# The logits of seven groups of tokens move from one bank of PSUM to another

## The chip, the cores and the metric

The kernel runs on one core of a Trainium2 chip. The metric is the device time of one execution in microseconds (us). The core's engines work side by side, each through its own queue in order: TensorE (PE; its weight loads are PEld), VectorE (DVE), ScalarE (ACT), GpSimd (POOL) and SyncE (SP), which issues most transfers. They wait for each other by semaphores.

## The reference, cut to what matters

The input x holds 16 sequences of 256 tokens of 128 numbers. Three layers follow each other, each on the normalised x and each added to x:

```python
x = x + 0.5 * ffn(layernorm(x))      # first: 8 experts, the 2 best of each token count
x = x + attention(layernorm(x))      # 16 heads of 4, over the 256 tokens of a sequence
x = x + 0.5 * ffn(layernorm(x))      # second, with the same experts
```

Both ffn layers choose the two experts of a token by `logits = xt @ gate_w.T + gate_b` and `top_k(logits, 2)`, weight the experts' outputs by a softmax over the two, and add them.

## The kernel before

PSUM, where TensorE writes its results, has eight banks (0 to 7) of 512 numbers in each of 128 partitions; the kernel indexes it as `ps[:, bank, column]`.

**Routing.** The tokens are cut into groups of 512: groups 0 to 7 are the input of the first ffn, 8 to 15 (the same tokens after attention) that of the second. The router takes a group through these parts. `pe_transpose` turns the normalised rows into bank `BANK[g]`, and ACT copies them to SBUF (`act_xT`). `pe_logits` (lines 354 to 361) writes the 32 columns of logits into bank `LOGITS[g]`: one product for the bias (line 357), four for the tiles of 128 tokens (line 360; the trace shows eight matmuls for the four). On DVE `dve_best` finds the largest logits (line 373), `dve_index` their indices (line 382), `dve_pick` the counts per expert (lines 415 to 426). `pe_positions` (lines 428 to 443) writes the running positions into columns 64 to 95 of `BANK[g]`; DVE reads them, and POOL sends the rows to memory, ordered by expert. For groups 8 to 14 `BANK` is 6 and `LOGITS` is 7; for group 15 both are 7.

**Attention.** It runs in steps s = 0 to 18, each of 16 slots k (`run_steps`, and one function per engine: `pe_step`, `act_step`, `dve_step`, `pool_step`, `sp_step`). Step s works on several sequences at once. In every slot PE issues two matmuls for the columns of sequence s-2 (`pe_cols`, line 1035), which ACT turns into exponentials (`act_exp`, line 1169), and two for the rows of sequence s (`pe_rows`, line 1051), of which DVE takes the maxima (`dve_max`, line 1351). Columns alternate between banks 3 and 4 and rows between banks 0, 1 and 2, so PE can be one or two slots ahead of ACT and two or three ahead of DVE. Products with the values (`pe_values`, line 1066) go to bank 5. The two remaining banks are shared by everything else:

- bank 6, `MISC_A`: positions, turned rows of a group, transposed x (`xT`), `otok0`, and `project` (the projections of a sequence, slot 15), in this order within a step;
- bank 7, `MISC_B`: `mT` (the transposed maxima, slot 2), logits (slot 3), `otok1` (slot 6), `oTs` (slot 9), `out` (slot 11), and `cols` (slot 15) where a part of the routing ends. `otok0` and `otok1` are the transposed outputs of attention (`pe_otok`, line 1106), in slots 13 and 6.

**What sets the order.** Slots and order are written out by hand: `AT` has the slot of each use, `USES` the order in a bank. Before a use of a shared bank `misc_free` (lines 1009 to 1014) makes PE wait until the use before it in that bank has been read. That wait is for the whole bank, although the columns may differ. The table of semaphores for it is in `misc_uses` (lines 989 to 1007): mT is free when ACT has copied it (`act_mT`, line 1188, in slot 3 behind that slot's exponential), logits when DVE has found the indices (`index_done`, line 382), `project` when DVE has formed the remainder of the projection (`dve_rem`, line 1342, in slot 0 of the step after), `otok0` and `otok1` when DVE has normalised them (line 1373).

**Groups in attention.** `turn` (lines 980 to 983) gives each of the groups 8 to 14 a pair of steps. The group is turned in slot 9 of the step s = 5, 7, ..., 17, and its logits come in slot 3 of the step after it, s = 6, 8, ..., 18 (seven steps), its positions in slot 8 of the same step. Group 15 is routed in the second ffn, by other code.

**The maxima's way.** The maxima of sequence s-1 are transposed into bank 7 in slot 2 of step s, copied by ACT, and sent by SP with four transfers into the operands (`sp_max`, line 1464) behind the twelve transfers of the operands of sequence s+1 (lines 1450 to 1457), which wait for a transfer of the pieces of the projection (line 1434). The first columns of step s+1 wait for the landing of those four (`m_in`).

Of the kernel before, what the change touches and what calls it, by code (L numbers as in the profile page):

```python
# [24 lines left out]
GROUPS = TOKENS // T  # L25
# [82 lines left out]
def wait(eng, sem, value):  # L108

    if value > 0:  # L110
        eng.wait_ge(sem, value)
# [79 lines left out]
def router(nc, c, xs, const, b_table, ps, x_rows):  # L191
# [2 lines left out]

    BANK = tuple(6 if g % 2 and g < EARLY else 7 for g in range(GROUPS)) + (6,) * (GROUPS - 1) + (7,)

    LOGITS = BANK[:GROUPS] + (7,) * GROUPS
    COLS_BANK = (0,) + (7,) * (PARTS - 1)

    COLS_BEFORE = (0, GROUPS - 1, GROUPS, 2 * GROUPS - 1)  # L200
# [3 lines left out]
    def sb(n, shape, dt=F32):  # L204
        return c.enter_context(nc.sbuf_tensor(f"route_{n}", shape, dt))
# [7 lines left out]
    xT = sb("xT", [P, T])  # L213
# [20 lines left out]
    own, cols = sb("own", [P, LISTED], BF16), sb("cols", [P, PARTS, 2 * CH, LISTED])  # L234
# [119 lines left out]
    def pe_logits(pe, g):  # L354

        pe.wait_ge(xT_done, g + 1)
        pe.matmul(ps[:, LOGITS[g], 0:TG * E], const["ident"][:], const["gb"][:].unsqueeze(1).broadcast_to([P, TG, E]),
                  start=True, stop=False)
        for t in range(TG):
            mm = pe.matmul(ps[:, LOGITS[g], t * E:(t + 1) * E], xT[:, t * P:(t + 1) * P], const["gw"][:], start=False, stop=(t == TG - 1))  # L360
        mm.then_inc(logits_ready, 1)
# [5 lines left out]
    def dve_best(dve, g):  # L367
        dve.wait_ge(logits_ready, g + 1)
        logits = ps[:, LOGITS[g], 0:TG * E].rearrange("p (t e) -> p t e", e=E)
        wait(dve, index_done, g)  # L370
# [8 lines left out]
    def dve_index(dve, g):  # L379
        logits = ps[:, LOGITS[g], 0:TG * E].rearrange("p (t e) -> p t e", e=E)  # L380
        for t in range(TG):
            i = nc.vector.max_index(top_i[:, t, :], top[:, t, :], logits[:, t, :])
        i.then_inc(index_done, 1)
        dve.wait_ge(index_done, g + 1)
        nc.vector.tensor_copy(top_f[:], top_i[:, :, 0:2]).then_inc(topf_done, 1)
# [523 lines left out]
def attention(nc, c, xs, ident, identb, wqk, wv, wo, bo_sb,  # L909
# [9 lines left out]
    SBK, O, MISC_A, MISC_B = (3, 4), 5, 6, 7  # L919
    SA = (0, 1, 2)  # L920
    HH = NH // 2
    def sb(n, shape, dt=F32):
        return c.enter_context(nc.sbuf_tensor(f"attn_{n}", shape, dt))
# [14 lines left out]
    xT = sb("xT", [HALF, S])  # L938
# [26 lines left out]
    def valid(b):  # L965
        return 0 <= b < NB

    def run_steps(eng, step):
        for s in range(NB + 3):
# [3 lines left out]

    AT = dict(turned=9, xT=11, otok0=13, project=15, mT=2, otok1=6, oTs=9, out=11, values3=1, values0=5,
              logits=UR + 3, positions=UR + 8, cols=UR + 15)
    USES = {MISC_A: ("positions", "turned", "xT", "otok0", "project"), MISC_B: ("mT", "logits", "otok1", "oTs", "out", "cols")}
    BATCH = dict(project=2, xT=2, mT=-1, otok1=-3, oTs=-3, out=-3, otok0=-2)
    ROUTE = 5

    def turn(s, k):  # L980

        g, odd = divmod(s - ROUTE, 2)
        return (g, odd * UR + k) if 0 <= g < GROUPS - 1 else (g, None)
# [5 lines left out]
    def misc_uses(s, bank):  # L989

        if s < 0:
            return [(name, [(semaphore, s + 3)]) for name, semaphore in (("xT", xT_done), ("project", rem_done))
                    if bank == MISC_B]
        uses = []
        for name in USES[bank]:
            if name in BATCH:
                b = s + BATCH[name]
                semaphore = dict(project=rem_done, xT=xT_done, otok0=norm_done, mT=mT_copied, otok1=norm_done,
                                 oTs=oTs_copied, out=x_updated)[name]
                value = dict(otok0=2 * b + 1, otok1=2 * b + 2).get(name, b + 1)  # L1000
                if valid(b):
                    uses.append((name, [(semaphore, value)]))
            else:
                g, u = turn(s, AT[name] % UR)
                if u == AT[name] and (name != "cols" or ends_part(GROUPS + g)):
                    uses.append((name, route["through"](name, GROUPS + g)))
        return uses

    def misc_free(eng, s, bank, name):
        before = [u for i in range(-2, s) for u in misc_uses(i, bank)]  # L1010
        before += itertools.takewhile(lambda u: u[0] != name, misc_uses(s, bank))
        first_free = [(blocks["y_copied"], LAST if bank == MISC_A else blocks["shared_until"]), (route["cols_done"], SECOND)]
        for semaphore, value in before[-1][1] if before else first_free:
            wait(eng, semaphore, value)
# [12 lines left out]
    def pe_cols(pe, b, sl, h, kc):  # L1027
        n = NH * b + h
        if kc == 0:
            if h == 0:  # L1030
                wait(pe, m_in, 64 * (b + 1))
            if not first(n, 2):
                wait(pe, exp_done, n - 1)
        r, at = divmod(h, HH)
        mm = pe.matmul(ps[:, SBK[h % 2], kc * S:(kc + 1) * S], half(ka[sl], r)[:, at, kc * P:(kc + 1) * P],  # L1035
                       half(qa[sl], r)[:, at, :], start=True, stop=True, tile_position=(r * P // 2, 0))
        if kc:
            mm.then_inc(cols_ready, 1)

    def pe_rows(pe, b, sl, k, j):  # L1040
        pair, qc = row_unit(k)
        n = UR * b + k
        if j == 0:
            if k == 0:
                wait(pe, ops_in, 16 * 12 * (b + 1))
                if first(b, 4):
                    wait(pe, ones_in, 32 * (b + 1))
            if not first(n, len(SA)):
                wait(pe, max_done, n - len(SA) + 1)
        r, at = divmod(2 * pair + j, HH)  # L1050
        mm = pe.matmul(ps[:, SA[n % len(SA)], j * S:(j + 1) * S], half(qa[sl], r)[:, at, qc * P:(qc + 1) * P],  # L1051
                       half(ka[sl], r)[:, at, :], start=True, stop=True, tile_position=(r * P // 2, 0))
        if j:
            mm.then_inc(rows_ready, 1)
# [17 lines left out]
    def pe_xT(pe, b):  # L1072
        wait(pe, xn_ready, b + 1)
        bank = misc_bank("xT", b)
        misc_free(pe, b - BATCH["xT"], bank, "xT")
        for j in range(2):
            mm = pe.transpose(ps[0:HALF, bank, j * P:(j + 1) * P], xn[:, j], ident[:])
        mm.then_inc(xT_ready, 1)

    def pe_mT(pe, b):  # L1080
        wait(pe, m_ready, b + 1)
        misc_free(pe, b - BATCH["mT"], MISC_B, "mT")
        for qc in range(2):
            mm = pe.transpose(ps[:, MISC_B, qc * HALF:(qc + 1) * HALF].bitcast(BF16),
                              mp[:, qc].rearrange("p a h -> p (a h)"), identb[:])
        mm.then_inc(mT_ready, 1)
# [37 lines left out]
    def pe_step(pe, s, sl):  # L1124
        for k in range(UR):
            for i in range(2):
                if valid(s - 2):
                    pe_cols(pe, s - 2, (sl - 2) % 4, k, i)
                if valid(s):
                    pe_rows(pe, s, sl, k, i)  # L1130
            if k == AT["mT"] and valid(s - 1):
                pe_mT(pe, s - 1)
            if k == AT["xT"] and valid(s + 2):
                pe_xT(pe, s + 2)
            if k == AT["otok1"] and valid(s - 3):
                pe_otok(pe, s - 3, 1)
            if k == AT["oTs"] and valid(s - 3):
                pe_oTs(pe, s - 3)
            if k == AT["out"] and valid(s - 3):
                pe_out(pe, s - 3)  # L1140
            if k == AT["otok0"] and valid(s - 2):
                pe_otok(pe, s - 2, 0)
            if k == AT["project"] and valid(s + 2):
                pe_project(pe, s + 2)
            for kc in range(2):
                if k - kc == AT["values3"] and valid(s - 3):
                    pe_values(pe, s - 3, 3, kc)
                if k - kc - AT["values0"] in (0, NJ, 2 * NJ) and valid(s - 2):
                    pe_values(pe, s - 2, (k - kc - AT["values0"]) // NJ, kc)
            g, u = turn(s, k)  # L1150
            if u == AT["turned"]:
                misc_free(pe, s, MISC_A, "turned")
                route["pe_transpose"](pe, GROUPS + g)
            if u == AT["logits"]:
                misc_free(pe, s, MISC_B, "logits")
                route["pe_logits"](pe, GROUPS + g)
            if u == AT["positions"]:
                misc_free(pe, s, MISC_A, "positions")
                route["pe_positions"](pe, GROUPS + g)
            if u == AT["cols"] and ends_part(GROUPS + g):  # L1160
                misc_free(pe, s, MISC_B, "cols")
                route["pe_cols"](pe, PARTS - 2)
# [402 lines left out]
    def sp(sp):  # L1565
        for s in range(NB + 3):
# [4 lines left out]
                pe=pe, act=act, pool=pool, dve=dve, sp=sp)  # L1571
# [425 lines left out]
```

## Time and profile before

| | |
|---|---|
| time, median of 3 runs | 677.22 us (676.42 to 680.09) |
| profiled execution, span from first to last instruction | 785.4 us |
| time of the profiled execution outside that span | not on the page |
| PE busy | 604.5 us, 77% of the span |
| DVE busy | 419.4 us, 53% |
| ACT busy | 362.7 us, 46% |
| mean granted TensorE clock | 0.847 |

In the rows below times are in microseconds from the span's start. A row of a timeline reads: start, duration, engine, line, operation, output<-inputs, forms, count, and in brackets the idle time of that engine just before and who ended it. "issue" stands for idle time that ended with nothing that the profile shows. The profiled execution is longer than the timed ones, so a duration of a row is not at once one of the timed runs.

### The profile page before, as it was taken

The page shows a single profiled execution, that of the slowest core. Times are in us where ns is not written, and L with a number is a line of the kernel's source. Part 1 is how long each engine was busy: PE and PEld are TensorE (multiplying, and loading weights), DVE is VectorE, ACT ScalarE, POOL GpSimd, SP SyncE. Part 2 cuts the span into 40 slices and gives each one's busy share as a digit, 9 for nine tenths or more (in the row PEclk, how much of TensorE's full clock was granted, in tenths as well). Part 3 has the DMA queues.
Part 4 walks back from the last instruction along what each step waited for, and adds up shares of the span by engine and source line. Part 5 has one row for each costly group of instructions (what it writes and reads, how often), then busy time and mean ns, then how long its engine had stood idle before and what let it go on. Part 6 is the DMA issues. An engine that isn't in the chain of part 4 may idle for free.

```text
span 785.4 us, 14606 instructions
## 1 busy us (share of the span) xinstructions
PE 604.5 (77%) x4465; PEld 401.6 (51%) x4465; DVE 419.4 (53%) x1578; ACT 362.7 (46%) x867; POOL 372.2 (47%) x458
## 2 busy tenths in 40 slices
PE   4147887779999777987786978887996777999950
PEld 3136776669988233333333424332323666888740
DVE  6536342613333877777776767767413533443425
ACT  1113232225554157675756666656552434454530
POOL 3863522870140664466666564513222465555550
PEclk9998887889999569898989788978655798999985
DMA  8555324356552221122111211110030244455419
GB/s 285 178 161 164 123 86 143 124 150 217 175 167 88 71 63 53 47 60 61 51 56 57 58 55 45 57 44 23 15 96 8 94 149 154 160 162 166 135 62 321
DMA packets 66155, 86.02 MB, mean 110 GB/s; under 512 B 11424, under 2 KB 46976, under 8 KB 66080
## 3 DMA queue, kind: packets, MB, share of 16 engines
q1 hardware_dynamic: 53312, 63.29, 25.1%
q0 software_dynamic: 8640, 17.97, 7.6%
q10 hardware_dynamic: 4128, 3.83, 1.4%
q8 instruction: 37, 0.61, 0.3%
q14 instruction: 38, 0.31, 0.1%
HBM read 31.85 MB, written 30.56 MB: 79 GB/s over the span
## 4 chain that ended last, share of the span: by engine, by line
PE 53%; issue 14%; DVE 7%; another core or an unknown queue 7%; ACT 7%; SPq 5%; DMA 3%; POOL 3%; ACTq 0%; POOLq 0%; DVEq 0%
PE ps L722 18%; PE ps L736 9%; PE ps L1035 7%; PE ps L1066 6%; ACT attn_pt L1169 3%; PE ps L1106 2%; PE ps L711 2%; SPq L1450 2%; SPq L1454 1%; PE ps L1051 1%; PE ps L360 1%; PE ps L737 1%; DMA second_y<-y_tokens 1%; POOL y_tokens L829 1%
## 5 line engine op out<-in xcount | busy, mean ns | idle before, releaser
L1351 DVE TENSOR_REDUCE attn_nm<-ps 128x2 f32<-128x512 f32 x256 | 169.1, 685 | 60.5 <-PE ps L1051 50.2
L1169 ACT ACTIVATE attn_pt<-ps 128x512 f32<-128x512 f32 x256 | 147.0, 594 | 107.2 <-PE ps L1035 93.1
L793 DVE SCALAR_TENSOR_TENSOR experts_act<-ps,route_cols,experts_silu 128x256 f32<-128x256 f32 x170 | 79.6, 482 | 199.4 <-ACT experts_silu L757 144.8
L722 PE MATMUL ps<-experts_xT,experts_w 128*128 128x256 f32 x680 | 181.4, 414 | 0.4 <-ACT experts_xT L763 0.4
L468 POOL DMA_INDIRECT x_rows<-route_xn,route_rows x128 | 125.1, 977 | 111.0 <-DVE route_rows L452 75.5
L722 PEld LDWEIGHTS ps<-experts_xT,experts_w 128*128 128x128 f32 x680 | 133.7, 207 | 18.8 <-ACT experts_xT L763 0.8
L1035 PE MATMUL ps<-attn_qa,attn_ka 64*128 64x256 bf16 x512 | 107.8, 312 | 43.1 <-ACT attn_pt L1169 22.7
L736 PE MATMUL ps<-w_table,experts_act 128*128 x680 | 109.2, 300 | 41.2 <-ACT experts_y_tokens L769 22.1
L757 ACT ACTIVATE experts_silu<-ps,route_cols 128x256 f32<-128x256 f32 x170 | 78.1, 477 | 99.0 <-PE ps L722 70.1
L736 PEld LDWEIGHTS ps<-w_table,experts_act 128*128 128x128 f32 x680 | 96.9, 205 | 46.2 <-issue 44.5
L1051 PE MATMUL ps<-attn_ka,attn_qa 64*128 64x256 bf16 x512 | 106.2, 310 | 6.0 <-DMA attn_qa<-kq_pieces 3.1
L829 POOL DMA_INDIRECT y_tokens<-experts_y_tokens,experts_to x78 | 74.7, 957 | 64.9 <-ACT experts_y_tokens L774 46.7
L1035 PEld LDWEIGHTS ps<-attn_qa,attn_ka 64*128 64x128 bf16 x512 | 35.7, 101 | 129.1 <-ACT attn_pt L1169 71.8
L1066 PE MATMUL ps<-attn_pt,attn_va 128*5 128x256 f32 x1024 | 94.9, 449 | 3.0 <-ACT attn_oT L1207 2.1
L1259 POOL DMA_INDIRECT attn_yg<-y_rows,route_y_at x64 | 62.9, 983 | 16.3 <-issue 15.1
L1051 PEld LDWEIGHTS ps<-attn_ka,attn_qa 64*128 64x128 bf16 x512 | 36.1, 100 | 17.2 <-DVE attn_nm L1351 9.9
L774 ACT ACTIVATE experts_y_tokens<-ps,experts_weight 128x128 f32<-128x128 f32 x78 | 24.6, 372 | 40.5 <-remote 24.7
L1274 POOL TENSOR_TENSOR attn_rstd<-attn_vare,neg_half 128x2 f32<-128x2 f32 x16 | 11.6, 725 | 63.4 <-DVE attn_vare L1336 62.8
L763 ACT ACTIVATE experts_xT<-ps 128x256 f32<-128x256 f32 x85 | 32.7, 384 | 19.4 <-remote 9.1
L711 PE MATMUL ps<-ident,experts_x 128*128 128x128 f32 x170 | 34.3, 286 | 9.1 <-issue 6.9
L300 POOL TENSOR_TENSOR route_rstd<-route_vare,neg_half 128x4 f32<-128x4 f32 x16 | 16.7, 1045 | 49.9 <-DVE route_vare L295 49.2
L737 PE MATMUL ps<-b_table,chosen 128*128 128x128 bf16 x170 | 38.8, 228 | 0.0
(173 smaller groups left out, 709.3 us busy)
## 6 DMA issues: line engine op xcount, KB each, us to landing
experts_w<-w_table SPq DMA_DIRECT2D x85, 256.0 KB
experts_x<-x_rows SPq DMA_DIRECT2D x85, 132.0 KB
y_rows<-experts_y_tokens SPq DMA_DIRECT2D x46, 128.0 KB, 1.8
x_rows<-no_rows SPq DMA_DIRECT2D x24, 132.0 KB
kq_pieces<-attn_kqp SPq DMA_DIRECT2D x16, 192.0 KB
x_rows<-route_xn,route_rows POOLq DMA_INDIRECT x128
second_y<-y_tokens SPq DMA_DIRECT2D x8, 256.0 KB, 7.0
second_y<-y_tokens ACTq DMA_DIRECT2D x8, 256.0 KB, 7.7
```

The costliest lines, as they stand in the source:

```text
L468: nc.gpsimd.indirect_dma_start(out=x_rows[REGION_OF[group_part(g)] % 2][:, :], out_offset=to, in_=xn[:, g % RX, t, :], in_offset=None).the ...
L722: mm = pe.matmul(ps[:, q % 2 * 2 + k, w * SLOTS:(w + 1) * SLOTS], m["w"][:, q % WR, at + k * P:at + (k + 1) * P], m["xT"][:, q % 2], start ...
L736: pe.matmul(o, m["act"][:, q % 2, k, i * P:(i + 1) * P], of_expert(w2_table, e, k * P, P), start=(k == 0), stop=False)
L757: nc.scalar.activation(m["silu"][:, q % 2, k], ps[:, q % 2 * 2 + k, 0:SLOTS], ACT.Silu, bias=route["col"](part, at, k)).then_inc(silu_done, 1)
L793: nc.vector.scalar_tensor_tensor(out=m["act"][:, q % 2, k], in0=ps[:, q % 2 * 2 + k, SLOTS:2 * SLOTS], scalar=route["col"](part, at, CH + ...
L829: nc.gpsimd.indirect_dma_start(out=y_tokens[:, :], out_offset=to, in_=m["y_tokens"][:, q % YR, i, :], in_offset=None).then_inc(y_sent[q % ...
L1035: mm = pe.matmul(ps[:, SBK[h % 2], kc * S:(kc + 1) * S], half(ka[sl], r)[:, at, kc * P:(kc + 1) * P], half(qa[sl], r)[:, at, :], start=Tru ...
L1051: mm = pe.matmul(ps[:, SA[n % len(SA)], j * S:(j + 1) * S], half(qa[sl], r)[:, at, qc * P:(qc + 1) * P], half(ka[sl], r)[:, at, :], start= ...
L1066: mm = pe.matmul(ps[32 * j:32 * j + DH + 1, O, (g % 2) * S:(g % 2 + 1) * S], va[b % VR][:, kc, NJ * g + j, :], pt[:, g % 2, j, kc * S:(kc ...
L1169: nc.scalar.activation(pt[:, g % 2, j, :], ps[:, SBK[h % 2], :], ACT.Exp, scale=SCALE).then_inc(exp_done, 1)
L1259: nc.gpsimd.indirect_dma_start(out=yg[:, b % YG, t, r, :], out_offset=None, in_=y_rows[region][:, :], in_offset=route["y_offset"](2 * b + ...
L1351: nc.vector.tensor_reduce(nm[:, qc, 2 * pair:2 * pair + 2], ps[:, SA[(UR * b + k) % len(SA)], :].rearrange("p (j t) -> p j t", t=S), AX.X, ...
```

## The change

The list of banks for the logits becomes the list for the positions, the use `logits` moves from the order of bank 7 to the head of the order of bank 6, and the wait in front of the logits asks for bank 6. Nothing else is edited; the instructions of all engines stay the same in number and order.

```diff
-    LOGITS = BANK[:GROUPS] + (7,) * GROUPS
+    LOGITS = BANK
...
-    USES = {MISC_A: ("positions", "turned", "xT", "otok0", "project"), MISC_B: ("mT", "logits", "otok1", "oTs", "out", "cols")}
+    USES = {MISC_A: ("logits", "positions", "turned", "xT", "otok0", "project"), MISC_B: ("mT", "otok1", "oTs", "out", "cols")}
...
             if u == AT["logits"]:
-                misc_free(pe, s, MISC_B, "logits")
+                misc_free(pe, s, MISC_A, "logits")
                 route["pe_logits"](pe, GROUPS + g)
```

Since `misc_free` looks up the use before, four waits of PE follow from the new order. The logits wait for the `project` of the step before (`rem_done`; in step 18, where there is none, for `otok0` of step 17) in place of `mT` of the same step (`mT_copied`). `otok1` waits for `mT` of the same step in place of the logits (`index_done`). The positions wait for the logits (`index_done`) in place of `project`. For group 15, 7 stays 7.

## Rows read from the trace of the kernel before

**Rows 1.** The page's first line: length of the profiled execution.
```profile
span 785.4 us, 14606 instructions
```

**Rows 2.** Stretch of the routed steps: us, busy time by engine, granted clock, DMA.
```profile
349.00:557.00 208.00, 165.28 (x1622) 71.54 (x1614) 147.54 (x468) 130.82 (x285) 108.72 (x141) 0.84 0.17 49
```

**Rows 3.** Waits of PE, 340 to 600 us: total, times, longest.
```profile
PE ps L1035 <- ACT attn_pt L1169: 19.8, 21, 2.5
...
PE ps L357 <- ACT attn_mT L1188: 5.6, 6, 0.9
...
PE ps L1106 <- DVE route_top_i L382: 2.8, 3, 1.4
```

**Rows 4.** Chain that ended last, step 10: start, length, work.
```profile
434.29 0.37 ACT attn_mT L1188
...
434.70 0.64 PE ps L357 x2
```

**Rows 5.** Timeline of step 8.
```profile
388.84 0.43 DVE L1342 TENSOR_TENSOR attn_rem<-ps,attn_kqp 128x256 f32<-128x256 f32 x1 [0.18 <-issue]
...
390.56 1.96 ACT L1169 ACTIVATE attn_pt<-ps 128x512 f32<-128x512 f32 x3
...
391.50 0.28 PE L1035 MATMUL ps<-attn_qa,attn_ka 64*128 64x256 bf16 x1
...
392.43 0.36 ACT L1188 ACTIVATE attn_mT<-ps 32x256 bf16<-32x256 bf16 x1
392.69 0.57 ACT L1207 ACTIVATE attn_oT<-ps 128x512 f32<-128x512 f32 x1
...
392.84 0.41 PE L357 MATMUL ps<-gate_b_sb,ident 128*128 128x32 f32 x2 [0.94 <-ACT attn_mT L1188]
...
393.08 1.04 PE L360 MATMUL ps<-gate_w_sb,route_xT 128*128 128x8 f32 x8
...
394.54 0.60 ACT L1169 ACTIVATE attn_pt<-ps 128x512 f32<-128x512 f32 x1 [1.27 <-PE ps L1035]
...
396.34 0.16 DVE L382 FIND_INDEX8 route_top_i<-route_top,ps 128x8 uint32<-128x8 f32 x1
...
396.65 1.09 PE L1106 MATMUL ps<-ident,attn_oT 128*128 128x128 f32 x4 [0.81 <-DVE route_top_i L382]
```

**Rows 6.** Timeline of step 10, PE: logits, and the transposes of otok1.
```profile
435.15 1.85 PE L360 MATMUL ps<-gate_w_sb,route_xT 128*128 128x8 f32 x8
...
439.41 1.11 PE L1106 MATMUL ps<-ident,attn_oT 128*128 128x128 f32 x4
```

**Rows 7.** Timeline of step 18: otok1 on PE, and DVE around it.
```profile
597.42 1.09 PE L1106 MATMUL ps<-ident,attn_oT 128*128 128x128 f32 x4 [1.35 <-DVE route_top_i L382]
...
598.38 0.17 DVE L426 TENSOR_TENSOR route_run<-route_run,route_gained 128x8 bf16<-128x8 bf16 x1
...
598.54 0.26 DVE L1369 RECIPROCAL attn_rsum<-ps 128x16 f32<-128x16 f32 x1
```

**Rows 8.** Issues of the maxima's transfers in step 8, first columns of step 9.
```profile
401.18 2.69 SPq L1464 DMA_DIRECT2D attn_qa<-attn_mT  x4
...
407.69 0.38 PE L1035 MATMUL ps<-attn_qa,attn_ka 64*128 64x256 bf16 x2
```

**Rows 9.** The same, steps 10 and 11.
```profile
444.75 2.71 SPq L1464 DMA_DIRECT2D attn_qa<-attn_mT  x4
...
449.69 0.27 PE L1035 MATMUL ps<-attn_qa,attn_ka 64*128 64x256 bf16 x1
```

**Rows 10.** Landing of such transfers, in the chain that ended last.
```profile
296.36 1.86 DMA attn_qa<-attn_mT
```

**Rows 11.** Stretches as in Rows 2: logits of step 8, stretches from the logits stall of steps 10 and 12.
```profile
392.80:394.10 1.30, 1.26 (x12) 1.25 (x14) 0.62 (x3) 0.46 (x1) 0.96 (x1) 1.00 0.41 109
...
432.50:442.80 10.30, 9.36 (x69) 4.60 (x63) 7.88 (x39) 4.46 (x11) 5.40 (x8) 0.50 0.22 60
...
476.90:483.70 6.80, 6.73 (x44) 3.73 (x44) 4.83 (x31) 2.27 (x6) 1.15 (x3) 0.50 0.17 45
```

## The prediction, before the changed kernel was seen

> **What bounds the kernel now.** I read the page first, for the length of the profiled execution: 785.4 us [rows 1]. Then the busy time by stretch, to see whether an engine is full in the routed steps of attention, the only place that the change touches. In 208 us PE is busy 165.28, DVE 147.54, ACT 130.82 and POOL 108.72 [rows 2]: none is full, so a step's length is set by who waits for whom. So I read the waits of PE in that stretch. The largest is the columns' for the exponentials (19.8 us in 21 times), which is the ordinary ring PE to ACT to PE. Two of the smaller ones are those that the change edits: the logits' first product behind ACT's copy of the maxima, 5.6 us in 6 times, none over 0.9, and the transposes of otok1 behind DVE's indices, 2.8 us in 3 times [rows 3]. Last I asked whether the first of these is on the chain that ended last. In step 10 it is: the copy of the maxima, then the logits [rows 4].
>
> The reader should see the stall whole in step 8. PE issues the columns and rows of slot 3 from 391.50. ACT runs three exponentials from 390.56 without a break, to 392.52, and only behind the last of them the copy of the maxima, at 392.43 (rows of one engine overlap a little), for 0.36 us. PE has nothing to do for 0.94 us until that ends, and starts the logits at 392.84. Because the queue is in order, the columns of slot 4 stand behind the logits, and ACT, done with its next copy at 393.26 (392.69 + 0.57), in turn is idle for 1.27 us until 394.54 [rows 5]. The stall is thus paid by both engines of the ring.
>
> **The change, part by part.** No instruction is added or removed, no transfer is moved past another, and SP's, POOL's, ACT's and DVE's queues keep their order. Only four waits of PE change.
>
> *Logits no longer wait for the copy of the maxima.* This takes 6 stalls of 0.94 us: 6 x 0.94 = 5.64, as the sum of the waits says [rows 3, 5]. There are six and not seven, because in step 18 no maxima are transposed. Bounds for each: nothing, if the time is given back before the step ends; 0.94, if all of it stays, and I take 0.94, because what comes next is not in the way. ACT had been idle 1.27 us for just these columns and takes 0.94 of that [rows 5]; DVE's next work in its queue is the search in these logits, and moves along.
>
> *Their new wait is for the remainder of the projection.* DVE ends it at 389.27 (388.84 + 0.43), and PE comes to the logits after the group of 391.50 [rows 5]: over 2 us to spare. Also, it stands on DVE ahead of the step's first maximum, which PE's rows of slot 3 need anyway. So I cost it at 0; without that cover PE would stand in front of the logits again, with all columns behind it, and the ceiling is the 0.94 that it replaces. In step 18 the logits follow otok0 of the step before, normalised some slots earlier; 0 too.
>
> *otok1 no longer waits for the indices.* DVE ends these at 396.50 (396.34 + 0.16) in step 8, and PE, idle for 0.81, starts the transposes at 396.65 [rows 5]. Of the three such waits the one in step 18 is 1.35 [rows 7], so 2.8 - 0.81 - 1.35 leaves about 0.65 for the third, in step 6 [rows 3]. What is late next? In step 18, DVE: it works on the group's counts until 598.55 and takes up otok1 at 598.54, whenever PE has written it [rows 7], so 1.35 is worth 0 there. In steps 6 and 8 PE's later slots need maxima that are a slot or more old, so I take both in full: 0.65 + 0.81 = 1.46. Bounds: 0 and 2.8. In step 10 there is no such wait now, since PE, on a slower clock, reaches otok1 at 439.41 after the indices [rows 6].
>
> *otok1's wait for the maxima's copy and the positions' wait for the indices* cost 0: the first is over some 4 us earlier in step 8 (392.79 against 396.65, rows 5), and the positions already need counts that DVE makes from the indices.
>
> *What ends the step next.* The columns of the next step wait for the maxima's transfers. Their issue begins behind twelve others that the stall does not hold up. In step 8 it ends at 403.87 (401.18 + 2.69); with 1.86 us for the landing [rows 10] that is 405.7, against columns at 407.69 [rows 8]: 2.0 us of room, more than the 0.94 + 0.81 that step 8 gains. Step 10 is the tight one: 447.46 + 1.86 = 449.32 against 449.69 [rows 9], 0.4 of room, so of its 0.94 us 0.54 is given back. Steps 6, 12 and 14 show the pattern of step 8, and behind step 16 the columns come much later.
>
> *Sum:* 5.64 + 1.46 - 0.54 = 6.56 us of the profiled 785.4. The profiled execution is 108 us longer than the median of 677.22, and no row says where; of its own time outside the span the page says nothing. I carry the 6.56 over as it is, because the stall is made of durations of ACT (what is left of an exponential, and a copy), not of PE's clock; scaled by 677/785 it would be 5.7. So 677.22 - 6.56 = 670.7 us. Its own range is 668.5 to 673.
>
> *TensorE's clock.* The granted clock is 1.00 (2.4 GHz) over the logits of step 8, and 0.50 (1.2 GHz) from 432.5, as PE stands in the stall of step 10, for 10.3 us, and again from the stall of step 12 for 6.8 us [rows 11]. Eight logits matmuls took 1.04 us at the one level and 1.85 at the other [rows 5, 6]. The Trainium skill ("TensorE: Matmul & The Clock Gate", Part 1) says that the gate follows how busy the array has lately been, so less idle time keeps it open; by that rule the change would gain more than the stalls themselves. The fall at 432.5 agrees with it [rows 11]. The first rival prices such a gain from the rows alone.
>
> **The rivals.**
>
> *A. The clock stays up as well.* In steps 10, 12 and 14 the fall comes with the stall. If it does not come, the eight matmuls save 0.81 each time, and the bias products and the slots behind them at least as much. Taking 1.0 for each of three steps: 6.56 + 3.0 = 9.6, so 667.6. For it: the fall at 432.5 stands in the stall [rows 11]. Against it: in step 8 the clock was still up over the logits although the stall was the same, so the idle time elsewhere in the step counts too.
>
> *B. The room is gone in the timed runs.* These are 108 us shorter, and if the steps are shorter while the transfers take what they take, the maxima's landing ends each step, as in step 10. Then a step gives 0 to 0.4 us; five steps and the 0.94 of step 16 (no transfer close behind it) make 0.9 to 2.9, in the middle 1.9: 675.3. For it: rows 9, and that no engine is full. Against it: 2.0 us of room in step 8 [rows 8]. That the new wait of the logits replaces the old one ends in the same place.
>
> *C. Slower: the clock falls more often.* PE, sooner at its next wait, idles in one longer piece there and is set to 1.2 GHz in stretches where it now runs at 2.4. A stretch like that of step 12 has 6.73 us of busy PE [rows 11]; at (1.85 - 1.04)/1.85 = 44% it costs 3.0 us. Four more of them cost 12 and leave 12 - 6.56 = 5.4 us more: 682.7. It decides from the third such stretch on. For it: steps 10 and 12 each have one already [rows 11]. Against it: the change only removes idle time from PE's queue.
>
> **How the numbers follow.** Forecast (about 670.7) 0.50, A 0.12, B 0.24, C 0.09; 0.05 is left for mixtures, spread evenly over no change and slower or faster. A measurement of this kernel tells about 0.5%, 3.4 us, from no change. Faster by more than that are the forecast and A, 0.61 with a share of the rest; B is within it, 0.28 with its share; slower 0.11. The range reaches down past A to 666.5 and up past B's middle to 676.5; C and the best end of A are left out.
>
> **What would show it.** In the changed kernel the wait of line 357 for the copy of the maxima is gone from PE's list, and no wait for the remainder (line 1342) has come in its place; the logits start within 0.2 us of the end of slot 3's columns; ACT's idle time before the exponential of slot 4 in step 8 goes from 1.27 to about 0.3; the wait of line 1106 for line 382 is gone; step 18 is as long as before. The prediction is wrong if the steps 6 to 16 start as far apart as now though the stalls are gone (B: PE then waits at slot 0 for the maxima's transfers), or if stretches at 0.5 of the clock grow by more than two (C).

## The result, and the profile after

The changed kernel takes 663.49 us (median of 6 runs, 662.25 to 666.57). The kernel before took 676.31 (median of 6). The ratio is 0.987, 95% interval 0.982 to 0.991. On the chip of the second set of experiments the same pair came out at 662.48 and 676.85, ratio 0.978 (0.973 to 0.984). Ratios here leave out runs more than 1.5% above the fastest of their kernel. The kernel is 9 to 15 us faster by these two ratios, and 12.8 and 14.4 by the medians (0.981 and 0.979, the first just outside its interval), where 6.56 was forecast. The forecast's own ratio, 0.990, lies inside the first interval and outside the second, and the median of 663.49 is below the 666.5 at which the prediction's range ends. The direction was as predicted, and the stalls are gone. How much that brings was not, and that is what the experiments are about.

The page of the changed kernel: the span, the busy time of each engine, and the granted clock in 40 slices.

```profile
span 661.1 us, 14606 instructions
...
PE 550.3 (83%) x4465; PEld 374.5 (57%) x4465; DVE 417.8 (63%) x1578; ACT 367.4 (56%) x867; POOL 373.7 (57%) x458
...
PEclk9999999999998579799898989989996999999985
```

The span of [rows 1], 785.4 us, can't be set against this. Profiled once more (the first experiment), the kernel before has a span of 674.3 us at a mean clock of 0.91. It is that second profile which is used as "before" from here on. Its waits of PE in the routed steps, 290 to 480 us (total, times, longest; the sixth stall, in step 16, ends at 480.30 and is not in it):

```profile
PE ps L1035 <- ACT attn_pt L1169: 10.6, 21, 1.8
PE ps L357 <- ACT attn_mT L1188: 4.7, 5, 0.9
PE ps L1106 <- DVE route_top_i L382: 3.1, 4, 0.9
PE ps L1035 <- DMA attn_qa<-attn_mT: 2.9, 3, 2.1
...
PE ps L1051 <- DVE attn_nm L1351: 0.2, 1, 0.2
```

The same of the changed kernel. The second and third rows of before, which answer to [rows 3], are gone. The rows' own wait for DVE's maxima (L1051) has grown from 0.2 to 3.4 us.

```profile
PE ps L1035 <- ACT attn_pt L1169: 11.8, 23, 1.9
PE ps L1051 <- DVE attn_nm L1351: 3.4, 10, 0.5
PE ps L1035 <- DMA attn_qa<-attn_mT: 2.7, 3, 1.9
```

Step 8 of the changed kernel, which answers to [rows 5]:

```profile
335.30 0.27 PE L1035 MATMUL ps<-attn_qa,attn_ka 64*128 64x256 bf16 x1
335.50 0.41 PE L357 MATMUL ps<-gate_b_sb,ident 128*128 128x32 f32 x2
...
336.10 0.36 ACT L1188 ACTIVATE attn_mT<-ps 32x256 bf16<-32x256 bf16 x1
...
337.20 0.60 ACT L1169 ACTIVATE attn_pt<-ps 128x512 f32<-128x512 f32 x1 [0.27 <-PE ps L1035]
...
338.18 0.66 PE L1106 MATMUL ps<-ident,attn_oT 128*128 128x128 f32 x4
...
338.78 0.16 DVE L382 FIND_INDEX8 route_top_i<-route_top,ps 128x8 uint32<-128x8 f32 x1
```

The logits start 0.20 us after the last column of slot 3 starts, and 0.60 before the start of the copy for which they used to wait. ACT's idle time before the next exponential is 0.27 instead of 1.27. otok1 runs before the indices are done.

The clock in the two traces is the surprise. Here are the stretches behind the logits of steps 6, 8, 12, 14 and 16 of the kernel before: length, busy time of PE, PEld, DVE, ACT and POOL, granted clock, share of DMA, GB/s. The logits of these steps started at 301.11, 339.07, 410.88, 449.02 and 480.30.

```profile
304.00:310.80 6.80, 6.08 (x47) 2.15 (x51) 5.68 (x28) 3.27 (x8) 3.65 (x6) 0.50 0.24 77
341.60:348.40 6.80, 6.03 (x47) 2.04 (x43) 5.94 (x30) 3.66 (x8) 3.29 (x6) 0.50 0.23 74
413.30:420.10 6.80, 6.15 (x47) 2.10 (x47) 6.05 (x32) 3.75 (x8) 1.17 (x4) 0.50 0.17 51
450.80:457.60 6.80, 6.55 (x69) 2.27 (x68) 6.56 (x30) 4.22 (x9) 0.53 (x1) 0.75 0.17 51
481.50:491.70 10.20, 9.79 (x67) 3.38 (x66) 6.50 (x43) 4.61 (x10) 2.99 (x3) 0.50 0.06 16
```

And the same stretches behind the logits in the changed kernel. All run at 1.00, and PE gets through more instructions in each.

```profile
300.00:306.80 6.80, 6.12 (x72) 3.17 (x71) 6.49 (x35) 4.81 (x11) 4.75 (x8) 1.00 0.25 71
338.00:344.80 6.80, 6.01 (x66) 2.52 (x62) 6.53 (x33) 4.97 (x12) 4.57 (x7) 1.00 0.28 74
406.00:412.80 6.80, 6.01 (x72) 2.62 (x75) 6.52 (x38) 4.82 (x12) 1.15 (x3) 1.00 0.18 57
442.00:448.80 6.80, 6.17 (x78) 2.52 (x79) 6.37 (x34) 4.50 (x10) 0.00 (x0) 1.00 0.15 45
472.00:482.00 10.00, 9.10 (x98) 3.63 (x96) 8.53 (x56) 7.36 (x16) 4.08 (x5) 1.00 0.10 30
```

So in five of the six steps with the stall the clock went from 2.4 to 1.2 GHz within 3 us of it, for 34 us together (half of the fourth stretch is at 2.4).

How far apart the steps are shows where the time went. Each number is the time from a step's first maximum on DVE (line 1351) to that of the next; the last column is from the last maximum of step 15 to the last update of attention (line 1382). "Stall filled" is experiment e5, below, and "after (second)" the changed kernel profiled again (e4).

```
                 0 to 5    6     7     8     9     10    11    12    13    14   behind 15
before (second)   95.1   18.74 19.22 18.59 17.57 17.15 18.47 18.56 17.96 17.94   41.0
stall filled      96.4   17.18 18.86 17.17 18.46 17.16 18.87 17.15 16.55 17.04   38.7
after             95.8   16.23 18.48 16.27 18.40 16.15 18.89 16.14 17.56 16.75   35.9
after (second)    95.8   16.17 17.68 16.86 17.37 17.48 19.28 16.55 17.45 16.77   35.9
```

The even steps, those with logits, lose 9.4 us together (91.0 to 81.5), and 7.2 by the second profile of the changed kernel (83.8). The odd ones hardly change (73.2, then 73.3 and 71.8). Behind step 15, where step 16 has its logits, 5.1 us go in both. In the first profile a stall of 0.94 that leaves takes 2.3 to 2.5 us off a step, except in steps 10 and 14, where it takes 1.0 and 1.2. (In the second, steps 8, 10 and 12 are 0.4 to 1.3 longer than in the first, so one step of one profile is no exact price.) Step 10 is the one with no fall of the clock behind it, and in step 14 the fall lasts half as long.

### The profile page after: what moved, and what is told of

It is laid out like the page before. It is cut to its first block, busy times and chain, and to the rows that moved or that the text cites. A ratio compares the mean times of both kernels' runs of the same rounds, so it can differ in the third digit from the quotient of the medians.

```text
span 661.1 us, 14606 instructions
## 1 busy us (share of the span) xinstructions
PE 550.3 (83%) x4465; PEld 374.5 (57%) x4465; DVE 417.8 (63%) x1578; ACT 367.4 (56%) x867; POOL 373.7 (57%) x458
## 4 chain that ended last, share of the span: by engine, by line
PE 44%; DVE 11%; POOL 11%; issue 11%; SPq 11%; DMA 6%; ACT 5%; POOLq 0%; ACTq 0%; DVEq 0%
PE ps L722 19%; PE ps L736 9%; DVE attn_nm L1351 4%; PE ps L1066 3%; PE ps L1035 3%; POOL x_rows L468 3%; PE ps L711 2%; SPq L1450 2%; DMA experts_x<-x_rows 2%; POOL attn_yg L1259 2%; SPq L851 2%; SPq L1454 2%; POOL route_rstd L300 1%; ACT attn_pt L1169 1%; DMA attn_qa<-attn_mT 1%
## 5 line engine op out<-in xcount | busy, mean ns | idle before, releaser
L722 PE MATMUL ps<-experts_xT,experts_w 128*128 128x256 f32 x680 | 168.6, 392 | 0.0
L722 PEld LDWEIGHTS ps<-experts_xT,experts_w 128*128 128x128 f32 x680 | 124.9, 194 | 14.7
L1035 PE MATMUL ps<-attn_qa,attn_ka 64*128 64x256 bf16 x512 | 100.5, 287 | 26.8 <-ACT attn_pt L1169 17.1
L757 ACT ACTIVATE experts_silu<-ps,route_cols 128x256 f32<-128x256 f32 x170 | 80.2, 473 | 74.3 <-PE ps L722 71.8
L1051 PE MATMUL ps<-attn_ka,attn_qa 64*128 64x256 bf16 x512 | 102.0, 297 | 9.5 <-DVE attn_nm L1351 6.7
L736 PE MATMUL ps<-w_table,experts_act 128*128 x680 | 99.7, 283 | 1.0 <-ACT experts_y_tokens L769 0.7
L736 PEld LDWEIGHTS ps<-w_table,experts_act 128*128 128x128 f32 x680 | 89.7, 192 | 3.0 <-issue 1.7
L1066 PE MATMUL ps<-attn_pt,attn_va 128*5 128x256 f32 x1024 | 83.7, 401 | 2.4 <-ACT attn_oT L1207 1.5
L1051 PEld LDWEIGHTS ps<-attn_ka,attn_qa 64*128 64x128 bf16 x512 | 34.0, 98 | 24.1 <-DVE attn_nm L1351 17.9
L1289 POOL TENSOR_TENSOR attn_kqp<-attn_rem,attn_kqp 128x256 bf16<-128x256 f32 x16 | 10.8, 676 | 48.9 <-ACT attn_kqp L1217 48.6
L711 PEld LDWEIGHTS ps<-ident,experts_x 128*128 128x128 f32 x170 | 23.9, 146 | 23.2 <-DMA experts_x<-x_rows 13.2
```

The source lines that it names most:

```text
L722: mm = pe.matmul(ps[:, q % 2 * 2 + k, w * SLOTS:(w + 1) * SLOTS], m["w"][:, q % WR, at + k * P:at + (k + 1) * P], m["xT"][:, q % 2], start ...
L736: pe.matmul(o, m["act"][:, q % 2, k, i * P:(i + 1) * P], of_expert(w2_table, e, k * P, P), start=(k == 0), stop=False)
L757: nc.scalar.activation(m["silu"][:, q % 2, k], ps[:, q % 2 * 2 + k, 0:SLOTS], ACT.Silu, bias=route["col"](part, at, k)).then_inc(silu_done, 1)
L1066: mm = pe.matmul(ps[32 * j:32 * j + DH + 1, O, (g % 2) * S:(g % 2 + 1) * S], va[b % VR][:, kc, NJ * g + j, :], pt[:, g % 2, j, kc * S:(kc ...
```

## The experiments

**The kernel before, once more.**

> The kernel before, unchanged, profiled a second time. Its profiled execution of 785 us was 108 us longer than its timed runs, that of the changed kernel 661 us. If that execution was an outlier, this one is near 675 us and its routed steps of attention are some 2 us shorter than 20; the stall of 0.94 us ahead of the logits and waits of 0.7 to 0.9 us of the transposes of otok1 for the indices are then there in all six steps. If profiling itself slows this kernel, it is near 785 us again. The time is that of before, ratio 1.00.

675.67 us, ratio 1.002 (0.998 to 1.006), span 674.3. The long profile of [rows 1] was one execution, not the kernel: no timed run of the kernel before, on any of the chips, is above 685.63.

**Which of the waits counts: each put back alone, and both.** The bank stays changed in all three; only PE's waits are put back.

```diff
             if u == AT["logits"]:
                 misc_free(pe, s, MISC_A, "logits")
+                if valid(s - 1):
+                    wait(pe, mT_copied, s)            # e1 and e3
...
             if k == AT["otok1"] and valid(s - 3):
+                g, u = turn(s, AT["logits"] % UR)
+                if u == AT["logits"]:
+                    for semaphore, value in route["through"]("logits", GROUPS + g):
+                        wait(pe, semaphore, value)      # e2 and e3
                 pe_otok(pe, s - 3, 1)
```

> The changed kernel, with the logits made to wait for the copy of the transposed maxima again (bank 6 stays). Theory (the gain is the sum of two waits of PE, the copy's the larger): six stalls of 0.94 us come back, 5 to 8 us slower than the changed kernel, so 668 to 671 us. Rival (only the copy's wait counted): all of the gain is gone, 673 to 677. Rival (the gain came from the clock or from the bank, not from the waits): within 2 us of the changed kernel's 663.5.

> The changed kernel, with the transposes of otok1 made to wait for the indices of the logits again. Theory: PE stood some 0.85 us ahead of the indices here in each of six steps, but DVE is what the steps then wait for, 0.3 to 0.5 us later; 2 to 4 us slower than the changed kernel, 665.5 to 667.5. Rival (only the copy's wait counted): as the changed kernel, 663.5. Rival (this wait was the larger part): 670 or more.

> The changed kernel with both waits put back: nothing of the change is left but the bank that the logits are written to. Theory: as before, 674 to 677 us. Rival (the bank itself or the place in the order of bank 6 gave the gain): near 663.5 us. Between them, both have a share.

Measured on one chip, where the kernel before took 675.25 (the changed kernel itself was not run there): e1 671.77, ratio 0.994 (0.991 to 0.998); e2 664.79, ratio 0.982 (0.976 to 0.987); e3 675.58, ratio 1.003 (1.000 to 1.007). With both waits back the gain is gone, so it was the waits and not the bank as such. The copy's wait alone takes back more than half: e1 keeps 3.5 us of a gain that is 10.5 in e2. The wait of otok1 for the indices is worth nothing that e2 can show once the logits are early (its 0.982 lies between the two ratios of the changed kernel), and 3.8 us while they are late (675.58 - 671.77). The waits of PE from 290 to 480 us tell why. Of e2 (its profiled execution and that of e1 are longer than their medians, so I take the waits from them and no lengths):

```profile
PE ps L1106 <- DVE route_top_i L382: 3.5, 5, 0.8
...
PE ps L1051 <- DVE attn_nm L1355: 0.4, 2, 0.2
```

In the changed kernel the first row is gone, and the second stands at 3.4 us, 10 times. PE gets past otok1 earlier and waits about the same time for DVE's maxima a slot later. DVE has the search, the indices, the counts and the maxima in one queue, and PE waits there for its maxima. In e1 no such wait takes its place (0.5 us in all), so there the 3.1 us of before really went:

```profile
PE ps L357 <- issue: 4.9, 5, 1.0
...
PE ps L1035 <- DVE attn_nm L1353: 0.5, 1, 0.5
```

The first row is put down to "issue". I read it as the copy's wait: it stands on the logits' first product, once in each of these steps, and the wait put back is the only thing that e1 has in front of it.

Where the stall is back, the falls of the clock are back too. In e3 they follow the logits of steps 6, 8, 12 and 14, which start at 301.65, 338.68, 412.10 and 447.54:

```profile
305.10:308.50 3.40, 3.36 (x27) 1.54 (x29) 3.25 (x15) 0.71 (x2) 2.67 (x5) 0.50 0.22 69
339.20:346.00 6.80, 6.80 (x52) 3.28 (x51) 5.27 (x33) 2.27 (x5) 3.67 (x6) 0.50 0.23 66
414.30:421.10 6.80, 6.24 (x49) 2.18 (x47) 6.23 (x32) 3.91 (x10) 1.15 (x3) 0.50 0.17 49
448.50:451.90 3.40, 3.40 (x26) 1.59 (x26) 2.83 (x20) 1.61 (x4) 0.00 (x0) 0.50 0.08 27
```

Counted over all profiles, a fall comes within 3.6 us behind the logits of steps 6 to 16 in 15 of 18 cases where the stall is there (5 of 6 in the second profile of before, 6 in e1, 4 in e3). It does in 2 of 42 where neither wait is there (the changed kernel twice, e6 to e10), and in 3 of 6 in e2, which has otok1's wait alone.

**The changed kernel beside the next three.**

> The changed kernel as it is, on the chip of the next three, so that they can be set against it. Every theory: 663 to 667 us, ratio 0.980 to 0.990 to the kernel before. PE waits for neither the copy of the maxima nor the indices.

662.48 us against 676.85, ratio 0.978 (0.973 to 0.984).

**The clock alone: the stall stays, and PE works in it.**

```diff
             if u == AT["logits"]:
+                if valid(s - 1):
+                    misc_free(pe, s, MISC_A, "positions")
+                    for _ in range(10):
+                        pe.matmul(ps[:, MISC_A, 0:P], identb[:], identb[:], start=True, stop=True)
                 misc_free(pe, s, MISC_B, "logits")
```

> The kernel before, with ten 128x128 matmuls on the identity put into the positions' bank (their result is thrown away) ahead of the logits in the six steps in which these wait for the copy of the maxima, so that PE works in the stall. The order of all that the kernel computes stays as it was, and the stall's length with it. Theory (half of the gain is TensorE's clock, which falls behind the stall): fewer stretches at half clock behind steps 6 to 16, 670 to 672 us, ratio 0.992 to 0.996. Rival (the stall's time and what waits behind it is all): ratio 0.999 to 1.004, since the steps are as far apart as before; if the extra matmuls themselves come late, 1.005 to 1.01.

668.84 us against 676.85, ratio 0.988 (0.983 to 0.992). Ten matmuls whose result nobody reads make the kernel before 8 us faster, twice what my theory gave it. Step 8 of e5, PE:

```profile
337.30 0.73 PE L1158 MATMUL ps<-identb 128*128 128x128 bf16 x10
338.31 0.41 PE L357 MATMUL ps<-gate_b_sb,ident 128*128 128x32 f32 x2 [0.27 <-ACT attn_mT L1192]
...
341.90 0.63 PE L1106 MATMUL ps<-ident,attn_oT 128*128 128x128 f32 x4 [0.85 <-DVE route_top_i L382]
```

and of the second profile of before:

```profile
339.07 0.41 PE L357 MATMUL ps<-gate_b_sb,ident 128*128 128x32 f32 x2 [0.94 <-ACT attn_mT L1188]
...
342.67 1.09 PE L1106 MATMUL ps<-ident,attn_oT 128*128 128x128 f32 x4 [0.75 <-DVE route_top_i L382]
```

Nothing is earlier: from the logits to otok1 it is 3.6 us in both, and otok1 waits for the indices as before. Only the four transposes take 0.63 instead of 1.09, and the clock is still up. The stretch behind them in e5 runs at 1.00, where that of before (341.60) is at 0.50:

```profile
341.00:347.80 6.80, 5.58 (x68) 2.57 (x66) 6.54 (x29) 4.83 (x12) 4.76 (x7) 1.00 0.25 72
```

Steps 6, 8 and 12 are 1.4 to 1.6 us shorter for it, and step 10, which had no fall, is as long as before (17.16 and 17.15): a control within the run. What is left in these four steps between e5 and the first profile of the changed kernel, 0.9 to 1.0 in each, has the size of the stall's own time. In the means of the compared runs of that chip: before 676.4 us at a mean clock of 0.910, e5 668.5 at 0.932, changed 662.1 at 0.933. So 7.9 us go with the clock and 6.4 at an equal clock (the ten matmuls fit into the stall: they end before ACT's copy, and PE still waits 0.27). The 49 compared runs of the kernel before on the three chips of the experiments (each against the mean on its own chip) fit that: 0.01 of mean clock goes with 3.9 us, so the 0.022 from before to e5 with 8.7. That is a correlation; e5 is the test.

**Control: the same ten matmuls where no stall is left.**

```diff
                 misc_free(pe, s, MISC_A, "logits")
+                if valid(s - 1):
+                    for _ in range(10):
+                        pe.matmul(ps[:, MISC_A, 0:P], identb[:], identb[:], start=True, stop=True)
```

> Control for the ten matmuls: the changed kernel with the same ten ahead of the logits in the same six steps, where no stall is left. Theory (they help only as the filling of a stall): not faster than the changed kernel; between equal and 6 x 0.73 = 4.4 us slower, 662 to 668, with as much half-clock time in the routed steps as without them. Rival (ten more matmuls keep the clock up by themselves, and the stall has no part in it): 655 to 660, and the half-clock stretches of steps 6 to 16 go.

664.63 us, on a chip where before took 673.5; ratio 0.988 (0.984 to 0.991), against 0.987 and 0.978 of the changed kernel. Not faster, as the theory has it. The rival may be right in a part: from step 6 to step 17 the profile has 6.8 us at half clock, against 13.7 and 17.1 in the two of the changed kernel. The mean clock of its runs, 0.938, can't be set against the 0.933 of the changed kernel, because the kernel before had 0.919 on this chip and 0.910 on the other. Of the steps with logits, step 6 is 16.69 instead of 16.23 and 16.17, and steps 8 and 10, 16.67 and 16.86, lie between the two profiles of the changed kernel. The changed kernel was not on that chip, so a small loss or none can't be told apart.

**Filling a wait where TensorE is not the bound.** In the first steps of attention TensorE runs 30.7 to 34.1 us at half clock in every other trace.

```diff
                     pe_rows(pe, s, sl, k, i)
+            if s == 0 or s == 1 and k >= 6:
+                misc_free(pe, 0 if s == 0 else 2, MISC_B, "mT")
+                for _ in range(30 if k == UR - 1 else 4):
+                    pe.matmul(ps[:, MISC_B, 0:P], identb[:], identb[:], start=True, stop=True)
```

> The changed kernel, with matmuls on the identity whose result is thrown away in the waits of the first two steps of attention, where TensorE runs 30.7 us at half clock in every execution (steps 0 to 2): four after each slot's rows in step 0 and from slot 6 of step 1 on, thirty at the end of each of the two. Theory (a wait filled with work keeps the clock up, here too): the stretch of 30.7 us goes or shrinks to below 20, and steps 0 to 2 together, 44.8 us, are 2 to 6 us shorter: 656 to 660. Rival (these steps are bounded by the transfers of the queries and keys and by DVE's maxima, not by TensorE's clock): the clock rises and the time stays, within 0.3% of the changed kernel; or up to 3 us longer, from the extra matmuls.

666.22 us, ratio 0.989 (0.986 to 0.992): no gain, the rival. The clock did as it was told. Step 0 in e9:

```profile
204.60:218.30 13.70, 13.59 (x136) 8.19 (x134) 12.91 (x26) 1.73 (x6) 7.77 (x11) 1.00 0.24 75
```

and in the changed kernel:

```profile
203.40:217.50 14.10, 9.09 (x42) 4.24 (x41) 12.75 (x26) 2.18 (x7) 8.29 (x12) 0.69 0.24 72
```

The clock goes from 0.69 to 1.00, and the step is only 0.4 us shorter: DVE is busy 12.9 of its 13.7 us, so the maxima bound it. The step behind it got 3.6 us longer (18.48 against 14.89). In the slots that I had left unfilled the clock fell, at 221.0, and the last filling then took 3.38 us ahead of the next work:

```profile
231.38 3.38 PE L1134 MATMUL ps<-identb 128*128 128x128 bf16 x30
```

**What ends the steps now: the maxima's transfers.** Two per step instead of four, from a layout in which both halves lie together.

```diff
-            for i in range(KM - KP):
-                for r in range(2):
-                    at = NH * i + HH * r
-                    sp.dma_start(half(qa[sl], r)[KP + i:KP + i + 1], mT[at:at + HH, :]).then_inc(m_in, 16)
+            for r in range(2):
+                sp.dma_start(half(qa[sl], r)[KP:KM], mT[NH * r:NH * (r + 1), :]).then_inc(m_in, 16)
```

> The changed kernel, with the maxima of a step laid out so that two transfers bring them into the queries instead of four: SP issues two fewer per step. Theory one (the room of the maxima's transfers is not used up in the steps): within 0.3% of the changed kernel, 662 to 667. Theory two (the columns of a step wait for these transfers as in step 10 of the kernel before, so their issue bounds the steps): 2 to 6 us faster than the changed kernel, and PE's wait for the transfers of the maxima, 2.7 us in steps 0 to 8, falls to below 1. [...]

658.40 us against 662.48 of the changed kernel on the same chip; ratio to before 0.973 (0.968 to 0.978). By the time it is theory two, though this interval and that of the changed kernel (0.973 to 0.984) touch. But PE's wait for these transfers did not go as it should have: from 200 to 600 us it is 8.3 us, against 12.1 and 9.1 in the two profiles of the changed kernel. SP's issue shrank as meant, in e6:

```profile
339.54 1.33 SPq L1463 DMA_DIRECT2D attn_qa<-attn_mT  x2
```

and in the second profile of before:

```profile
347.52 2.71 SPq L1464 DMA_DIRECT2D attn_qa<-attn_mT  x4
```

But the gain lies in steps 0 to 5 (90.7 us instead of 95.8 in both profiles of the changed kernel). The routed steps 6 to 14 are nearly as long as there (154.5; 154.9 and 155.6). So in these the maxima's way through SP is not the bound, and that speaks against rival B's mechanism.

**What ends the steps now: POOL.** The chain that ended last in the changed kernel, steps 8 and 9 (start, length, work):

```profile
337.41 0.60 DVE attn_nm L1351
...
338.38 0.58 DVE route_top_i L382 x4
...
340.60 0.69 DVE attn_nm L1351
...
341.34 0.28 PE ps L1051
...
349.50 0.96 POOL x_rows L468
...
351.73 0.69 POOL attn_kqp L1289
```

It runs through DVE's queue, and then through POOL, whose second piece (L1289) stands behind the sends of a group's rows. In e7 the sends of five groups go one step later, in two halves, ahead of that step's bias and combine:

```diff
+        before, odd = (s - ROUTE) // 2 - 1, (s - ROUTE) % 2
+        if 0 <= before < GROUPS - 3:
+            route["pool_send"](pool, GROUPS + before, range(odd * TG // 2, (odd + 1) * TG // 2))
         if valid(s + 2):
             pool_bias(pool, s + 2)
...
-        if u == 0 and g > 0:
+        if u == 0 and g == GROUPS - 2:
...
-        if u == UR and s < NB + 2:
+        if u == UR and g == GROUPS - 3:
```

> The changed kernel, with the sends of the rows of five groups put one step later on POOL and ahead of that step's bias and combine, half in each of two steps, so that the second piece of the step's work on POOL is not behind six sends. Theory (the steps behind the logits now end with POOL's sends, as the chain of waits has it in steps 7 and 8): 3 to 8 us faster than the changed kernel, 656 to 661. Rival (POOL's lateness is caught up in the next step): within 0.3% of it; or slower by up to 4 us, if the rows come too late for the experts' products.

658.52 us, ratio 0.974 (0.969 to 0.978): the theory by its time, again with an interval that overlaps that of the changed kernel. The same place in e7; the piece now starts 0.53 us after POOL came free, when ACT has its input:

```profile
346.97 0.72 POOL L1270 TENSOR_TENSOR x_tokens<-x_tokens,attn_yg 128x256 f32<-128x256 f32 x1
348.23 0.67 POOL L1289 TENSOR_TENSOR attn_kqp<-attn_rem,attn_kqp 128x256 bf16<-128x256 f32 x1 [0.53 <-ACT attn_kqp L1217]
```

The odd steps 7 to 13 take 68.8 us, those of the changed kernel 71.8 and 73.3 in its two profiles. That alone shows little: in e9, whose sends stand where those of the changed kernel do, they take 68.3. What the order did is seen on the piece itself. From the end of ACT's input to its start it loses 5.0 and 5.6 us over the seven steps 7 to 13 in the two profiles of the changed kernel, 5.9 in e9, and 1.5 in e7. That these 4 us are the gain is likely, not shown.

**Both of these.**

> The changed kernel with both: two transfers for a step's maxima instead of four, and the sends of five groups one step later and behind each other in two halves. Each alone was some 4 us faster than the changed kernel (658.4 and 658.5 against 662.5), the first in steps 0 to 5 (90.7 us against 95.8), the second in the odd steps 7 to 13 (68.8 against 71.8). Theory (the two act in different steps): the gains add, 653 to 656, ratio to the kernel before 0.965 to 0.970. Rival (both free the same engine): 657 to 660.

651.25 us where before took 673.5; ratio 0.967 (0.963 to 0.971), as the theory has it: this fits gains that add. The interval lies clear of both intervals of the changed kernel, which that of neither edit alone does. This is the fastest version: by its ratio and those of the changed kernel (0.978 and 0.987) another 1.1 to 2.0%, 8 to 13 us. Steps 0 to 5 take 90.2 us, and the piece on POOL loses 2.0.

## Why the prediction was right in direction and wrong in size

- **The six stalls, 5.64 us: right, and about right in size.** The wait of line 357 is gone, the logits start 0.20 us behind the start of slot 3's last column, and ACT's idle time went from 1.27 to 0.27, as named beforehand. At an equal clock the changed kernel and e5 differ by 6.4 us, and in their first profiles by 0.9 to 1.0 in each of steps 6, 8, 10 and 12.
- **The new wait for the remainder, 0: right.** No row of PE waits for line 1342.
- **otok1's indices, 1.46: wrong.** The wait left as predicted, and it was longer in an ordinary execution than in the long profile (3.1 us in steps 6 to 14, against 0.65 + 0.81). But e2 shows no worth of it on top of the first. The step that failed is "PE's later slots need maxima that are a slot or more old": the rows wait for those maxima for 3.4 us now.
- **The room of step 10, -0.54: the wait came, and the time does not follow it.** The first columns of step 11 wait 0.29 us for the maxima's transfers before, and 0.44 and 1.56 in the two profiles of the changed kernel:

```profile
389.12 0.28 PE L1035 MATMUL ps<-attn_qa,attn_ka 64*128 64x256 bf16 x1 [0.29 <-DMA attn_qa<-attn_mT]
...
384.22 0.28 PE L1035 MATMUL ps<-attn_qa,attn_ka 64*128 64x256 bf16 x1 [0.44 <-DMA attn_qa<-attn_mT]
...
384.99 0.39 PE L1035 MATMUL ps<-attn_qa,attn_ka 64*128 64x256 bf16 x1 [1.56 <-DMA attn_qa<-attn_mT]
```

Over the routed steps these waits are 2.9 us before and 2.7 and 5.3 after, and e6, in which steps 9, 11 and 13 don't wait for the transfers at all, has routed steps of nearly the same length.

- **The clock, 0 in the forecast: the step that failed, 7.9 us (before against e5).** Rival A's mechanism came in addition to the forecast, with a price too small: 3.0, from 1.0 for each of three steps. It had a chance of 0.12, and its evidence was misread on both sides. The fall at 432.5 did not come "as PE stands in the stall of step 10": the logits there start at 434.70 behind 0.94 of idle time, so the stall began at 433.76. And step 8, held against A because the clock was up over its logits [rows 11], has its fall right behind them. The stretch from 394.10 runs at 0.57, because the clock falls at 395.0:

```profile
434.70 0.64 PE L357 MATMUL ps<-gate_b_sb,ident 128*128 128x32 f32 x2 [0.94 <-ACT attn_mT L1188]
...
394.10:402.00 7.90, 7.08 (x62) 2.48 (x63) 7.22 (x38) 4.12 (x10) 3.17 (x5) 0.57 0.24 71
```

Steps 6 and 16 of that profile have theirs 2.2 and 2.3 us behind the start of the logits, and step 12 in the stall. So the pattern could be read beforehand in four of the six steps.

- **The price of a stretch.** Rival C priced one at 3.0 us, by 44% of 6.73 us of busy PE, where A took 1.0. The same stretch was cheap where its going was a gain and dear where its coming was a loss. By C's rule the two of [rows 11] come to (9.36 + 6.73) x 0.44 = 7.1, near what was measured, but that is luck. The five of the second profile would come to some 13.8 (half of the fourth counted, an estimate). e5 against before gives 1.4 to 1.6 for those of steps 6, 8 and 12, where the rule gives 2.7.
- **What e5 says of the rule.** In e5 only 0.27 of each 0.94 us without work is left, and the mean clock rises from 0.910 to 0.932. The Trainium skill ("TensorE: Matmul & The Clock Gate", Part 1) has the gate follow how busy the array has recently been. e5 against before agrees with that.
- **The basis.** The sum was made against an execution of 785.4 us, some 100 above every timed run. Carrying the stalls' 6.56 over unscaled was right, because ACT's durations make them (0.94 in both profiles).
- **The chances.** 0.61 for a faster result is below the sum of its own parts, 0.50 and 0.12. No other number rests on it.
- **Step 18 as long as before: nearly.** From its logits to the last update 6.8 us before, 6.5 after.

Rival B did not come out in the time, though in steps 0 to 5 two transfers instead of four bring 5 us. Rival C did not: the half-clock stretches between step 6 and the end of attention went down, from 61 us to 24 and 27 in the two profiles of the changed kernel.

## What to carry to other kernels

A short stall of TensorE costs its own length and, in the stretch behind it, whatever the lower clock takes; price both, and use the same price for a stretch that goes as for one that comes. Read the granted clock behind a stall too, not only in it. To tell the two apart, fill the stall with matmuls that nobody reads: what the time gains is the clock's part. It was worth nothing where another engine set the step (e9). Before a removed wait is counted, look for the next wait of the same engine a slot later. Here otok1's wait was worth 3.8 us while the logits were late, and nothing that could be measured once they were early, because a wait of about the same length for DVE's maxima stood behind it.

## What was not expected of the hardware

One profiled execution of an undisturbed kernel was 785.4 us, another 674.3, with a mean clock of 0.847 and 0.91. Of the 111 us between them, 51 lie ahead of attention, none in steps 0 to 5, 33 in the rest of attention and 27 behind it. The long profile puts 7% of its chain that ended last down to "another core or an unknown queue", and the chain of the other has no such row; what that was stays open. And 0.94 us without a matmul, six times in 676 us, goes with 7.9 us more through the clock (before against e5, where 0.27 of each is left), above the 5.6 us that these stalls last.
